# Constant products among TensorE's turnings, and four other edits, in a graph layer followed by a mixture of experts

**Trace summary.** The page is one execution under the profiler, slowest core; times in us unless marked ns, Lnnn a source line. Parts: engine busy times, 40 slices in busy tenths (PEclk is TensorE's granted clock), DMA queues, the critical chain, the costliest instruction groups (busy, mean ns, idle before and its releaser), DMA issues.

```text
span 575.4 us, 8409 instructions
## 1 busy us (share of the span) xinstructions
PE 505.3 (88%) x3145; PEld 436.3 (76%) x3145; DVE 393.6 (68%) x646; ACT 304.3 (53%) x582; POOL 219.4 (38%) x164
## 2 busy tenths in 40 slices
PE   2688998999999999996999970799999999999980
PEld 2466776888888888885799960697989989899870
DVE  6598789998888888822554541244767867678683
ACT  2566773555555555542555430457585765957620
POOL 4678237764444444440034462000032150331525
PEclk9999999999999999997555555799999999999995
DMA  8600049200000000001437667520182562835201
GB/s 219 127 1 1 1 157 332 88 2 1 1 0 1 1 2 2 0 1 45 156 79 168 149 149 222 139 74 9 65 243 72 168 169 86 238 86 169 66 13 27
DMA packets 43297, 50.75 MB, mean 88 GB/s; under 512 B 11433, under 2 KB 34968, under 8 KB 43256
## 3 DMA queue, kind: packets, MB, share of 16 engines
q1 hardware_dynamic: 30536, 40.60, 24.5%
q0 software_dynamic: 12144, 9.08, 6.7%
q10 hardware_dynamic: 576, 0.52, 0.4%
HBM read 29.79 MB, written 22.23 MB: 90 GB/s over the span
## 4 chain that ended last, share of the span: by engine, by line
PE 71%; DVE 11%; issue 6%; ACT 5%; DMA 4%; POOL 2%; SPq 0%; POOLq 0%; DVEq 0%; ACTq 0%
PE PS L938 23%; PE PS L892 6%; PE PS L1111 4%; PE PS L1113 4%; PE PS L1112 4%; PE PS L1035 4%; PE PS L1097 4%; PE PS L1098 4%; PE PS L1099 4%; DMA R<-dispatched_rows 2%; PE PS L1007 2%; PE PS L1019 2%; PE PS L872 2%; PE PS L1049 2%; DVE OHR L1276 1%
## 5 line engine op out<-in xcount | busy, mean ns | idle before, releaser
L938 PE MATMUL PS<-YS,A 125*125 125x512 f32 x625 | 158.8, 402 | 3.3 <-DVE XY L1318 2.5
L662 ACT ACTIVATE A<-PS 125x500 fp32r<-125x500 f32 (+1 forms) x175 | 90.0, 597 | 83.4 <-PE PS L892 83.4
L938 PEld LDWEIGHTS PS<-YS,A 125*125 125x125 f32 x625 | 111.5, 186 | 28.1 <-issue 3.9
L596 POOL DMA_INDIRECT out<-yb,tok_i x32 | 51.0, 1593 | 170.1 <-issue 103.8
L1504 DVE TENSOR_TENSOR hid_lo<-hid,hid_hi 128x492 fp32r<-128x492 f32 x64 | 42.8, 668 | 52.3 <-ACT hid_hi L792 52.3
L787 ACT ACTIVATE hid<-PS,b1c 128x492 f32<-128x492 f32 x64 | 42.8, 669 | 57.8 <-PE PS L1099 50.8
L1111 PE MATMUL PS<-w_hi,hid_hi 128*123 128x256 f32 x256 | 73.1, 286 | 0.0
L1113 PE MATMUL PS<-w_hi,hid_lo 128*123 128x256 f32 x256 | 71.9, 281 | 0.0
L1112 PE MATMUL PS<-w_lo,hid_hi 128*123 128x256 f32 x256 | 71.8, 280 | 0.0
L548 POOL TENSOR_TENSOR acc<-acc,dev 125x512 f32<-125x512 f32 x23 | 35.4, 1538 | 82.0 <-ACT dev L699 82.0
L1276 DVE TENSOR_TENSOR OHV<-vT,lane_v 128x3150 bf16<-128x3150 bf16 x25 | 65.7, 2627 | 0.0
(11 more groups left out here) (197 smaller groups left out, 891.8 us busy)
## 6 DMA issues: line engine op xcount, KB each, us to landing
raw<-in_L_ffn_w SPq DMA_DIRECT2D x16, 1024.0 KB, 7.3
dispatched_rows<-empty SPq DMA_DIRECT2D x8, 917.0 KB
tail<-dispatched_rows SPq DMA_DIRECT2D x8, 469.0 KB
R<-dispatched_rows SPq DMA_DIRECT2D x8, 448.0 KB
XY<-in_x SPq DMA_DIRECT2D x5, 560.0 KB
out<-XY SPq DMA_DIRECT2D x5, 448.0 KB
dispatched_rows<-empty SPq DMA_DIRECT2D x8, 90.1 KB
out<-yb,tok_i POOLq DMA_INDIRECT x32, 6.4
```

Source lines behind the costliest of these rows:

```text
L596: pool.indirect_dma_start(out=out, out_offset=bass.IndirectOffsetOnAxis(ap=tok_i[:, e % 2, j:j + 1], axis=0), in_=yb[:, e % 2, j, :], in_o ...
L662: act.activation(A[(t + 1) % 2][:, :, c[0] * CN:(c[0] + n) * CN].rearrange("p q (c w) -> p c q w", w=CN), PS[0:NP, count_bank(t, s), 0:n * ...
L938: mm = pe.matmul(o, A[(t + 1) % 2][:, q, :], YS[:, q].rearrange("p c d -> p (c d)"), start=(i == 0), stop=(i == NT - 1))
```

**Starting point.**

| what | value |
|---|---|
| median of three runs | 577.13 us |
| the profiled execution's own time, and its span | 577.1 us, 575.4 us |
| busy: PE, DVE, ACT, POOL | 505.3, 393.6, 304.3, 219.4 us |
| TensorE's mean granted clock | 0.9 of full |
| column sums end, in the chain of waits | 270.02 us |
| first turning back begins; last counting product ends | 273.03 us; 341.80 us |
| last scatter of rows lands; rows of expert 0 are there | 355.59 us; 360.25 us |
| first product of expert 0 | 364.60 us |
| PE busy in 300 to 310, 310 to 320 us | 10.00 us, 10.00 us |
| ACT, DVE busy in 300 to 310 us | 5.54, 5.47 us |

**Reference program.**

```python
def reference(x, src, dst, conv_w, conv_b, self_w, bias, gamma, beta, gate_w, gate_b, w1, b1, w2, b2):
    h = layernorm(x)
    out = gcn_conv(h, edges, conv_w, conv_b) + h @ self_w + bias   # degree-normalised sums over edges
    mean, var = out.mean(0), ((out - out.mean(0)) ** 2).mean(0)
    x = x + relu((out - mean) * rsqrt(var + 1e-5) * gamma + beta) + h
    h = layernorm(x)
    logits = h @ gate_w + gate_b                 # 8 experts
    idx = argmax(softmax(logits)); prb = softmax(logits)[idx]
    pos = running count of the tokens of expert idx - 1
    kept = pos < 489                             # capacity ceil(1.25 * 3125 / 8)
    buf[idx, pos] = h                            # rows dispatched to 8 x 489 slots
    y = relu(buf @ w1[e] + b1[e]) @ w2[e] + b2[e]
    return x + nan_to_num(y[idx, pos] * prb * kept)
```

**Change tried.** There are five parts.

1. `keep_clock(bank, n)` issues n bfloat16 products of a constant with itself, 500 columns each, into a PSUM bank that the next real work overwrites. Four stand ahead of the column sums, two with each late tile, eight behind the sums; two ahead of each turning back and two ahead of each second turning (13 pairs); sixteen between the landing of the last scatter and the rows of expert 0.
2. The last three tiles' deviations (two before) go to a buffer of their own, wait for nothing of GpSimd, and are summed by TensorE itself; those of tiles 22 and 23 are issued ahead of the last tile's finish.
3. Token counts of earlier tiles: one product with a carried sum (`carry`), made by VectorE, in place of one product for each earlier tile. `place` comes in the same turn as `choose`.
4. The weights of expert 1 are loaded behind the first rows instead of ahead of the wait for the scatters. Rows are turned, copied and awaited one half (k) at a time.
5. Results of expert 6 are scaled by VectorE and finished in four parts among the hidden tiles of expert 7, instead of after them. In the first stage, norms(0) and the low part of the weights change places, and the sorting's steps come two tiles later.

```diff
-DIRECT = 13
+DIRECT = 15
...
-        W_AT, RV_AT, DEG_AT, BUILD_AT = 4, 7, 12, 16
+        W_AT, RV_AT, DEG_AT, BUILD_AT = 6, 9, 14, 17
...
-    BY_POOL = NT - 2
+    BY_POOL = NT - 3
...
-            weights(1)
             sp.wait_ge(scattered, 16 * NT)
             for b in range(2):
                 load_rows(b, b)
+            weights(1)
...
+            def keep_clock(bank, n):
+
+                for _ in range(n):
+                    pe.matmul(PS[0:NP, bank, 0:4 * NP].rearrange("p (c n) -> p c n", c=4), upper[:],
+                              upper[:].unsqueeze(1).to_broadcast([NP, 4, NP]), start=True, stop=True)
...
             for u in range(2):
                 turn_z(u)
+            keep_clock(X2_BANK, 4)
             pe.wait_ge(acc_done, BY_POOL + 1)
-            column_sums(acc, True)
+            column_sums(acc, 0, True)
+            column_sums(acc, 1)
...
             for t in range(BY_POOL, NT):
+                pe.wait_ge(dev_ready, t + 1)
+                column_sums(dev_of(t), 0)
+                keep_clock(X2_BANK, 2)
                 pe.wait_ge(squared, t + 1)
-                mm = column_sums(dev[:, t % 2], False)
+                mm = column_sums(dev_of(t), 1)
             mm.then_inc(sums_done, 1)
+            keep_clock(X2_BANK, 8)
...
                 if u >= 1:
                     pe.wait_ge(x2_ready, u)
+                keep_clock(X2_BANK, 2)
...
                 if u >= 1:
                     pe.wait_ge(h2T_ready, u)
+                keep_clock(H2_BANK, 2)
...
-                for t in range(t0):
-                    add(t, t0, start=(t == 0))
+                    pe.wait_ge(carried, n)
+                    add(carry[:, (n - 1) % 2], t0, start=True)
...
+            pe.wait_ge(h2T_ready, NU)
+            pe.wait_ge(scattered, 16 * NT)
+            keep_clock(H2_BANK, 16)
             turn_rows(0)
...
+            for t in range(NT - LAG, NT - 1):
+                deviate(t)
             finish_tile(NT - 1)
-            for t in range(NT - LAG, NT):
-                deviate(t)
+            deviate(NT - 1)
...
+            e = NX - 1
+            for f in range(KF):
+                low_hidden(e, f)
+                if f == 0:
+                    probabilities(e - 1)
+                    tokens(e - 1)
...
+                elif f == KF // 2 - 1:
+                    low_part(e, 1)
+                elif f in (1, 5):
+                    take_result(e - 1, f // 4)
+                    beyond(e - 1, f // 4, f // 4 + 1)
+                elif f in (2, 6):
+                    finite(e - 1, f // 4, f // 4 + 1)
+            for j in range(2, 4):
+                take_result(e - 1, j)
+                beyond(e - 1, j, j + 1)
+                finite(e - 1, j, j + 1)
```

More of the change, by code:

```diff
@@ L29 @@
 LAST_BANKS = (0, 1, 6, 7)
-DIRECT = 13
-OLD_HIGH = {13: [0], 14: [1], 15: [2], 16: [3], 24: [4]}
-OLD_LOW = {15: [0], 16: [1], 17: [2], 22: [3], 24: [4]}
-ONEHOTS = {13: (0, 0), 14: (0, 1), 18: (1, 0), 20: (1, 1)}
+DIRECT = 15
+OLD_HIGH = {15: [0], 16: [1], 17: [2], 24: [3]}
+OLD_LOW = {17: [0], 18: [1], 19: [2], 24: [3]}
+ONEHOTS = {15: (0, 0), 16: (0, 1), 20: (1, 0), 22: (1, 1)}
 def gnn_then_moe(nc, x, src, dst, conv_w, conv_b, self_w, self_b, gamma, beta,
@@ L92, in xw_bank @@
     def xw_bank(t):
-        return (2, 3)[t % 2] if t <= DIRECT else (4, 5, 2, 3)[(t - DIRECT - 1) % 4]
+        return (2, 3)[t % 2] if t <= DIRECT else (5, 4, 2, 3)[(t - DIRECT - 1) % 4]
     assert NT * NP == N and NCH * NP == E and SC <= SLOTS and GROUP_PAIRS[-1][1] == NU and NX % 2 == 0 and LN2 % 2 == 0
@@ L146, in gnn_then_moe, with dev_of @@
         OHV = [p.place(f"OHV{b}", [128, CPT, LN2], BF16) for b in range(2)]
+        last_dev = Part("oh", "oh").place("last_dev", [NP, NT - BY_POOL, 2, D])
+        def dev_of(t):
+            return dev[:, t % 2] if t < BY_POOL else last_dev[:, t - BY_POOL]
         p = Part("y", "y")
@@ L202, in gnn_then_moe @@
         pick = p.place("pick", [NP, NT, NX], BF16)
+        carry = p.place("carry", [NP, 2, NX], BF16)
+        taken = p.place("taken", [NP, NX])
         e8 = p.place("e8", [SP4, 2, 4, NX])
@@ L280, in gnn_then_moe @@
         ZT_BANKS, X2_BANK, H2_BANK, LG_BANKS, CT_BANKS, S_BANK = (0, 1), 2, 3, (4, 5), (6, 7), 6
-        W_AT, RV_AT, DEG_AT, BUILD_AT = 4, 7, 12, 16
-        ROOTS = {2: 2, 7: 3, 12: 4}
+        W_AT, RV_AT, DEG_AT, BUILD_AT = 6, 9, 14, 17
+        ROOTS = {2: 2, 9: 3, 14: 4}
         consts, ident_ready, search_consts = (sem(s) for s in ("consts", "ident_ready", "search_consts"))
@@ L322, in gnn_then_moe @@
                              "logits_done"))
-        picked, counted, slots_ready, scattered = (
-            sem(s) for s in ("picked", "counted", "slots_ready", "scattered"))
+        picked, carried, counted, slots_ready, scattered = (
+            sem(s) for s in ("picked", "carried", "counted", "slots_ready", "scattered"))
         raw_ld = [sem(f"raw_ld{half}") for half in range(2)]
@@ L459, in _ @@
             for e in range(2, NX):
-                sp.wait_ge(r_turned, e - 1)
+                sp.wait_ge(r_turned, KD * (e - 1))
                 load_rows(e, e % 2)
@@ L698, in square @@
                 act.wait_ge(dev_ready, t + 1)
-                act.activation(dev[:, t % 2, 1], dev[:, t % 2, 0], ACT.Square).then_inc(squared, 1)
+                act.activation(dev_of(t)[:, 1], dev_of(t)[:, 0], ACT.Square).then_inc(squared, 1)
             for t in range(NT):
@@ L776, in high_rows @@
             def high_rows(e):
-                act.wait_ge(r_turned, e + 1)
-                act.activation(buf_hi[:], PS[:, 0:KD, 0:SC], ACT.Copy).then_inc(buf_hi_ready, 1)
+                for k in range(KD):
+                    act.wait_ge(r_turned, KD * e + k + 1)
+                    act.activation(buf_hi[:, k], PS[:, k, 0:SC], ACT.Copy).then_inc(buf_hi_ready, 1)
             def hidden(e):
                 for f in range(KF):
-                    if e >= 1 and f == 2:
+                    if e >= 1 and f == (0 if e == NX - 1 else 2):
                         exponentials(e - 1)
@@ L813, in _ @@
                     high_part(e + 1, 0)
-                if e >= 1:
+                if 1 <= e < NX - 1:
                     ready_to_take(e - 1)
@@ L936, in aggregate @@
                     if t == 0:
-                        pe.wait_ge(y_lo_ready, max(low_count(q), low_count(DIRECT + 9)))
+                        pe.wait_ge(y_lo_ready, max(low_count(q), low_count(max(p for p in range(NT) if xw_bank(p) == P_BANKS[0]))))
                     mm = pe.matmul(o, A[(t + 1) % 2][:, q, :], YS[:, q].rearrange("p c d -> p (c d)"), start=(i == 0),
@@ L977, in turn_z, with column_sums @@
                 mm.then_inc(z_turned, 1)
[L979 to L983, removed]
+            def column_sums(source, c, first=False):
+                for k in range(KD):
+                    mm = pe.matmul(PS[:, S_BANK, c * KD + k:c * KD + k + 1], source[:, c, k * 128:(k + 1) * 128],
+                                   ones[:, 0:1], start=(first and k == 0), stop=False, skip_group_check=True)
                 return mm
@@ L1045, in counts, with add @@
                     return PS[0:NP, bank, (t - t0) * NX:(t1 - t0) * NX].rearrange("p (t e) -> p t e", e=NX)
-                def add(t, after, start=False, stop=False):
-                    return pe.matmul(counts(after), ones_bf[0:NP],
-                                     pick[:, t].unsqueeze(1).to_broadcast([NP, t1 - after, NX]),
+                def add(row, after, start=False, stop=False):
+                    return pe.matmul(counts(after), ones_bf[0:NP], row.unsqueeze(1).to_broadcast([NP, t1 - after, NX]),
                                      start=start, stop=stop, skip_group_check=True)
@@ L1054, in count_tokens @@
                 if n >= 1:
-                    pe.wait_ge(picked, n)
-                for t in range(t0):
-                    add(t, t0, start=(t == 0))
+                    pe.wait_ge(carried, n)
+                    add(carry[:, (n - 1) % 2], t0, start=True)
                 pe.wait_ge(picked, n + 1)
@@ L1060, in count_tokens @@
                 for t in range(t0, t1 - 1):
-                    mm = add(t, t + 1, stop=(t == t1 - 2))
+                    mm = add(pick[:, t], t + 1, stop=(t == t1 - 2))
                 mm.then_inc(counted, 1)
@@ L1078, in turn_rows @@
                 pe.wait_ge(r_ld[e % 2], 32 * (e // 2 + 1))
-                for j in range(4):
-                    for k in range(KD):
+                for k in range(KD):
+                    for j in range(4):
                         mm = pe.transpose(PS[:, k, j * SP4:(j + 1) * SP4], R[:, e % 2, j, k * 128:(k + 1) * 128],
                                           ident[0:SP4, 0:SP4])
-                mm.then_inc(r_turned, 1)
+                    mm.then_inc(r_turned, 1)
             def hidden(e):
-                pe.wait_ge(buf_hi_ready, e + 1)
-                pe.wait_ge(buf_lo_ready, e + 1)
                 pe.wait_ge(w_hi_ready, 2 * e + 1)
```

(97 more changed lines are left out.)

**Predicted.** TensorE's clock was taken as the bound where the change acts. Savings of 14 + 1 + 5 + 4 + 3 - 2 + 5 + 1 = 31 us gave 546 us, range 532 to 564 us.

**After the run.** Faster: a run takes 3.9% less time than it did.

The changed kernel takes 554.65 us (median of four runs, 551.58 to 555.26), the kernel before beside it 576.71 us: a ratio of 0.9613, 95% interval 0.9571 to 0.9655, so about 22 us less.

A forecast was written before the change was run, and what follows sets the result against it.

The forecast's parts named there:

- The pairs at full clock: Stage of the pairs of tiles: products of constants hold the clock, 4.2 us a pair, about 14 us less over 13 pairs.
- The carried counts: Token counts in the pairs' stage: most of the last 22 products, 2.36 us, go; 1 us added, being partly counted already.
- The column sums: Ahead of the batch norm: at full clock, with all but the last tile summed early, batch norm starts 5 us sooner.
- The last scatter: Last scatter of rows, landing after 7.01 us: without expert 1's weights in the queues, about 4 us less.
- Expert 0 warm and by halves: Start of expert 0: it starts warm and by halves, for 3 us less.
- Expert 1's later weights: Loading of expert 1's weights: they come later and may cost 2 us.
- The end: GpSimd's last scatters: with expert 6's gone before, 5 us less, after some delay of expert 7 by VectorE's extra work.
- The first stage: First stage of the kernel: its changes give perhaps 1 us.
- evidently do not bring the clock back: From column sums to expert 0: TensorE's work, nearly all turnings, does not restore the clock from 0.50; no separate size given.
- The way to a slower kernel: Sparse products do not hold the clock, cost 0.41 us each, add some 28 us; 590 us; chance of slower 0.08.

**Why the prediction held in its range, and where it was wrong.**

The largest single cause of the 22 us is the clock in the stage between batch norm and experts. There TensorE was the bound at a granted clock of 0.50, and four products of constants a pair hold it at 1.00. The stage shows it without the rest:

| from the first turning back to the last slots, us | without products | with products |
|---|---|---|
| kernel before | 69.6 (clock 0.50) | 55.9 (clock 1.00; 60 products) |
| with the other edits | 65.5 (clock 0.50) | 52.7 (clock 1.00; 86 products) |

So 12.8 to 13.7 us of the stage's 16.9 us are the clock, and 3.2 to 4.1 us come from the other edits. Of the whole kernel's time the products take less: added alone to the kernel before they bring 577.27 us to 565.21 us (12.1 us), and added last they bring 561.81 us to 554.65 us (7 us). The other four edits together are worth 15.5 us without the products (577.27 to 561.81 us) and 10.6 us with them (565.21 to 554.65 us). The two overlap, as the products also lie in the way of the column sums, where the other edits gain.

The forecast was 546 us, with 532 to 564 us as range; 554.65 us came. The range held, and partly because misses of opposite sign met: counts and expert 0 were put too low, column sums, last scatter and the end too high. Term by term:

- The pairs at full clock were to bring 14 us, from half of 5.3 us of TensorE a pair, four products and waits: 12.8 to 13.7 us by the table. That was right, and so was its reason that the other engines then matter: a pair took 3.75 us (7.5 us for two), VectorE being busy for 8 of ten.
- The carried counts (one product with a carried sum in place of one for each earlier tile) were to bring 1 us beyond that: 3.8 us of time when they alone were added, at the halved clock. The term was mis-sized: the forecast looked only at the last count's 22 products of 2.36 us, but TensorE was full through the stage, so the products of the counts before them cost time too.
- The column sums were to end so much sooner that the batch norm starts 5 us earlier; the stage behind it started 0.1 us earlier. The reordering itself was right: with the products of the pairs as the only ones, the sums ended at 265.05 us, 5.0 us sooner than before (270.02 us). What failed is that the forecast put nothing down for the ten products ahead of and among the sums: they took 3.20 us in that path. Nor did they keep the "full clock" that it counted on: it fell to 0.50 near 265 us, with them in the stream. The sums ended at 269.43 us.
- The last scatter was to land 4 us sooner without expert 1's weights ahead of it: 1.6 us. The term was mis-sized: the transfer went from 7.01 to 5.32 us, and the time from the last slots to its start did not change (5.94 and 5.99 us), as GpSimd scattered without pause from 321.2 us on. With the weights still ahead it took 7.01 to 11.38 us in three kernels, with the weights behind 3.73 to 5.74 us in five, so one trace gives the gain only roughly.
- Expert 0 warm and by halves was to bring 3 us: 1.7 us to the first product. More came behind it, in the 2.3 us until expert 7, as its products take 0.23 us from the start where they took 0.41 us until about 367 us. Expert 1's later weights were to cost 2 us: no loss is seen in either leg.
- The end was to bring 5 us: nothing. With expert 6 finished as before the kernel took 554.35 us. This step failed outright. GpSimd's queue did get shorter, but the work moved onto VectorE, which was already the engine that the hidden tiles wait for; TensorE lost 2.45 us there. The forecast allowed "some delay" and gave it no number.
- The first stage was to bring 1 us: the aggregation ended 0.6 us sooner in the profiled execution. The second tile's products began at 90.39 instead of 92.58 us, but TensorE was busy for only 2.93 of 5 us in 85 to 90 us, waiting for VectorE, and the clock was 0.66 in 90 to 95 us. In the execution without products the clock was low in another place (0.83 in 70 to 80 us, 1.00 in 90 to 95 us) and the aggregation ended 3.0 us sooner than in the changed kernel. So one profiled execution can't price this edit.

One more sentence fell: that turnings "evidently do not bring the clock back". In the kernel before TensorE was nearly full with them at 0.50 from 280 to 340 us; yet with turnings put in place of all products of constants the clock was 1.00 from 276 to about 302 us and the kernel took 557.22 us, and a kernel with the carried counts alone reached 1.00 in 280 to 300 us with no added work. One unchanged run of the kernel before took 562.53 us. The way to a slower kernel that the prediction named, 590 us because sparse products do not hold the clock, did not occur: it was 1.00 from 274 to 310 us. What the products buy is mostly certainty. Without them the changed kernel took 561 to 563 us three times and 551.60 us once; with them or with the pairs' products alone it never took more than 556.12 us in eight runs. In the kernel before the certainty was less full: with products, three runs took 565 us and one 569.16 us.

The Trainium skill ("TensorE: Matmul & The Clock Gate", Part 4, PE-mode transpose) says that the full clock does not engage for transposes, as they do not count as a busy TensorE in the way other work does. The runs here differ, and they decide: in a stream that was mostly turnings it was 1.00 from 276 to about 302 us. They agree in degree: that clock dropped again near 302 us, that of the kernels with products did not.

What stays open: why the clock comes back in some executions of a kernel without products and not in others, and how few products would do. The Trainium skill ("TensorE: Matmul & The Clock Gate", Part 1) says that the moment of a change varies between runs of one kernel; nothing measured here shows what chooses. Of the other four edits only the carried counts and the finish of expert 6 were measured by themselves. The reordered sums, the order of the last loads and the first stage are read from traces, one execution each.

**What to carry to other kernels.**

Where TensorE is full at the halved clock with small or turning work, look at the clock as well as at the work: 60 cheap products in the same stream gave 12 us. Put them where the clock is needed for long; in the path of a short reduction they are a cost (34 of 86 products here, those around the column sums and those ahead of expert 0, were worth nothing in sum: 554.54 us without them, 554.65 us with them). Before moving work off the last engine of a chain, add up the busy time of the engine that takes it, window by window; here the time behind TensorE's last product was shortened by 3 us and its last product came later by as much.

**What the runs showed of the hardware.**

TensorE's clock can take different courses through the same instructions. Executions of one kernel without products fell into two kinds, 9 to 14 us apart: 576.46 and 562.53 us (mean clock 0.90 and 0.933), 572.7 and 560 to 563.5 us (0.903 and 0.935 to 0.937), 562 and 551.60 us (0.905 to 0.908 and 0.94). One trace of the second kind shows the clock at 1.00 from 280 us and at 0.50 again from about 308 us. How busy TensorE was in a stretch does not tell its course here: with turnings added the clock rose in 274 to 276 us, where TensorE was busy for 1.49 of 2 us, and in the changed kernel without products it stayed at 0.50 in 290 to 300 us, where TensorE was busy for 9.77 of 10 us.

GpSimd's scatters took longer beside VectorE's long float32 subtractions. The timelines of GpSimd and of VectorE in the changed kernel (start us, us, engine, line, operation, instructions, idle before):

```profile
325.68 1.19 POOL L593 DMA_INDIRECT dispatched_rows<-XY,slot_i  x1 [0.30 <-issue]
327.17 1.89 POOL L593 DMA_INDIRECT dispatched_rows<-XY,slot_i  x1 [0.31 <-issue]
329.37 1.90 POOL L593 DMA_INDIRECT dispatched_rows<-XY,slot_i  x1 [0.30 <-issue]
331.57 1.19 POOL L593 DMA_INDIRECT dispatched_rows<-XY,slot_i  x1 [0.30 <-issue]
```

```profile
325.66 4.54 DVE L1478 TENSOR_TENSOR w_lo<-raw,w_hi 128x2048 fp32r<-128x2048 f32 x2
```

A scatter takes 1.19 us. The one that starts with the subtraction of the weights' low parts (325.68 us, the subtraction running from 325.66 to 330.20 us) takes that too, and the two behind it take 1.9 us. In the kernel before, two that start while the same operation runs took 2.37 and 1.90 us. This stands side by side in each trace and was not tested alone, so that the one slows the other is not shown.
